# Local attention: the floor under the squared norms as a reduction over pairs

## What was changed

`ss` becomes a tile of pairs: place 0 of a pair takes the sum of squares, place 1 holds the constant 1e-24, filled once per phase. The floor is now a reduction over each pair with the maximum, from `ss` into a new tile `floor`, which ScalarE reads. The sums of squares wait for the reduction of the step before, since they write into `ss`, which that reduction reads.

```diff
-        ss = sb("ss", [S, 2 * WH])
+        ss, floor = sb("ss", [S, 2 * WH, 2]), sb("floor", [S, 2 * WH])
...
-                    nc.scalar.activation(rn[i][:, :], ss[:, :], ACT.Ln, scale=2.0 ** 32).then_inc(ln_done, 1)
+                    nc.scalar.activation(rn[i][:, :], floor[:, :], ACT.Ln, scale=2.0 ** 32).then_inc(ln_done, 1)
...
-            dve.wait_ge(tabled, 1)
+            nc.vector.memset(ss[:, :, 1], 1e-24).then_inc(tabled, 1)
+            dve.wait_ge(tabled, 2)
...
-                nc.vector.reduce_sum(ss[:, WH * j:WH * j + WH], sq[j][:, :, :], AX.X).then_inc(ss_done, 1)
+                    dve.wait_ge(ss_max, n)
+                nc.vector.reduce_sum(ss[:, WH * j:WH * j + WH, 0], sq[j][:, :, :], AX.X).then_inc(ss_done, 1)
...
-                    nc.vector.tensor_scalar(ss[:, :], ss[:, :], 1e-24, None, ALU.max).then_inc(ss_max, 1)
+                    nc.vector.tensor_reduce(floor[:, :], ss[:, :, :], AX.X, ALU.max).then_inc(ss_max, 1)
```

## The computation

```python
def l2norm(t):
    return t / jnp.clip(jnp.linalg.norm(t, axis=-1, keepdims=True), 1e-12)

q, k, v = (to_heads(q), to_heads(k), to_heads(v))   # 8 heads of 64
q = l2norm(q) * qs
k = l2norm(k) * ksc
q, k = rotary_xpos(q, k)
o = local_attention(q, k, v)                        # windows of 64, softmax
```

## The kernel as it stood

| what | value |
|---|---|
| time, median of 3 (lowest, highest) | 3722.03 us (3720.81, 3723.74) |
| profiled execution: its own time, span of its trace | 3730.87 us, 3729.1 us |
| busy over the span: PE, DVE, ACT, POOL | 83%, 74%, 68%, 35% |
| the same from 2400 to 2600 us, inside the first local attention | 89%, 87%, 85%, 48% |
| granted TensorE clock, mean of the span | 0.945 |
| chain that ended last: ACT, PE, DVE | 16%, 16%, 9% |
| chain that ended last, share of the floor (L2481) | 1% |
| VectorE, row maxima's bias 128x4 (L2489), mean of one | 163 ns |
| VectorE, reciprocal 128x4 (L2456), mean of one | 178 ns |
| VectorE, tensor_tensor 128x16 in another phase (L787), mean of one | 216 ns |
| ScalarE idle before all exponentials of the local attention (L2381) | 5.7 us |

### Profiler output for the unedited kernel

One profiled execution on the slowest core, in us unless ns is written; L12 is line 12 of the kernel. 1 busy time (PEld: TensorE's weight loads), 2 busy tenths in 40 slices (PEclk: granted clock), 3 DMA queues, 4 the chain that ended last, 5 costly groups with the idle time before them and its releaser, 6 DMA issues. The chain is left out here.

```text
span 3729.1 us, 79673 instructions
## 1 busy us (share of the span) xinstructions
PE 3083.3 (83%) x23892; PEld 2192.5 (59%) x23892; DVE 2761.7 (74%) x7214; ACT 2539.7 (68%) x5664; POOL 1309.0 (35%) x1671
## 2 busy tenths in 40 slices
PE   6759998777997387888886888888898898888888
PEld 3326777456887265666554566666654566666654
DVE  6866666754665766888787888888754888888766
ACT  6647776544665245777675888888754788888855
POOL 0011121574444112333333444444421444444433
PEclk8869998898999698999998999999999999999999
DMA  4123333332222644555422000000011000000021
GB/s 155 59 93 86 90 97 115 97 109 68 61 63 67 203 143 136 178 173 173 130 68 80 12 18 23 20 17 23 28 51 60 10 21 23 17 20 23 31 71 56
DMA packets 170819, 276.48 MB, mean 74 GB/s; under 512 B 26042, under 2 KB 100964, under 8 KB 169956
## 3 DMA queue, kind: packets, MB, share of 16 engines
q1 hardware_dynamic: 133876, 146.54, 13.5%
q0 software_dynamic: 36576, 117.92, 9.4%
q10 hardware_dynamic: 176, 9.58, 0.8%
HBM read 196.43 MB, written 87.11 MB: 76 GB/s over the span
## 5 line engine op out<-in xcount | busy, mean ns | idle before, releaser
L2257 POOL TENSOR_TENSOR window_P<-window_P,window_rec 128x512 f32<-128x512 f32 x256 | 265.7, 1038 | 573.3 <-DVE window_rec L2456 573.3
L2381 ACT ACTIVATE window_P<-window_pS,window_bias,window_rn 128x128 f32<-128x128 f32 x1024 | 371.7, 468 | 5.7 <-DVE window_bias L2489 2.8
L2265 POOL TENSOR_TENSOR window_rot<-window_A,window_B 128x512 f32<-128x512 f32 x256 | 326.0, 1273 | 133.4 <-DVE window_B L2443 133.4
L2318 PE MATMUL window_pS<-window_kTm,window_qT 128*128 128x256 f32 x1024 | 268.5, 385 | 0.0
L2452 DVE TENSOR_REDUCE window_total<-window_P 128x4 f32<-128x512 f32 x256 | 175.5, 686 | 108.8 <-ACT window_P L2381 108.8
L2411 ACT ACTIVATE window_PT<-window_pT 128x512 f32<-128x512 f32 x256 | 139.1, 596 | 171.5 <-PE window_pT L2328 171.5
L1750 DVE SCALAR_TENSOR_TENSOR moe_Hf<-moe_pU,moe_act_g 128x512 f32<-128x512 f32 x208 | 143.4, 689 | 141.0 <-PE moe_pU L1496 86.4
L1607 ACT ACTIVATE moe_act_g<-moe_pG 128x512 f32<-128x512 f32 x208 | 125.8, 605 | 153.0 <-PE moe_pG L1496 107.5
L2318 PEld LDWEIGHTS window_pS<-window_kTm,window_qT 128*128 128x128 f32 x1024 | 199.6, 195 | 36.9 <-issue 1.1
L1428 POOL DMA_INDIRECT expert_rows<-moe_y,moe_xt x144 | 150.4, 1044 | 169.4 <-ACT moe_y L1562 130.4
L809 DVE TENSOR_REDUCE cross_top<-cross_pS 128x4 f32<-128x308 f32 x256 | 121.6, 477 | 118.4 <-PE cross_pS L623 111.1
(11 more groups left out here) (370 smaller groups left out, 9841.5 us busy)
## 6 DMA issues: line engine op xcount, KB each, us to landing
cross_bias<-in_bias POOLq DMA_DIRECT2D x62, 616.0 KB, 4.9
geglu_x<-tokens SPq DMA_DIRECT2D x48, 256.0 KB, 2.8
expert_slots<-in_empty_slots ACTq DMA_DIRECT2D x1, 9360.0 KB, 33.6
moe_xt<-expert_slots SPq DMA_DIRECT2D x36, 260.0 KB, 2.8
cross_x<-tokens SPq DMA_DIRECT2D x32, 256.0 KB, 3.2
cross_xr<-tokens SPq DMA_DIRECT2D x32, 256.0 KB, 3.4
moe_X<-expert_rows SPq DMA_DIRECT2D x16, 512.0 KB, 4.6
ffn_x<-tokens SPq DMA_DIRECT2D x32, 256.0 KB, 2.7
```

The source lines that it names most:

```text
L2257: nc.gpsimd.tensor_tensor(P[i][:, h, :], P[i][:, h, :], rec[:, h].unsqueeze(2).to_broadcast([S, 4, S]), ALU.mult).then_inc(p_normed, 1)
L2265: nc.gpsimd.tensor_tensor(rot[j][i][:, :, :], A[j][:, :, :], Bm[j][:, :, :], ALU.add).then_inc(rot_done, 1)
L2318: last = nc.tensor.matmul(pS[j][:, 2 * c:2 * c + 2, :], qT[:, 2 * j + c, :], kTm[:, 2 * j + c, :, :], start=False, stop=(c == 1), skip_gro ...
L2381: nc.scalar.activation(P[i][:, h, :], pS[h // 4][:, h % 4, :], ACT.Exp, bias=bias[:, h:h + 1], scale=rn[i][:, h:h + 1]).then_inc(exp_done, 1)
```

## Measured

New time over old: 0.9975, so close to no change.

| | before | after | ratio (95% interval) |
|---|---|---|---|
| first comparison, 8 runs each, median | 3723.48 us | 3713.93 us | 0.9975 (0.9964 to 0.9986) |
| second comparison, 23 runs of before and 12 of after, median | 3723.09 us | 3719.84 us | 0.9986 (0.9978 to 0.9995) |

The change makes the kernel faster, by a quarter per cent in the first comparison and by 0.14% in the second (the quotient of the two medians alone would be 0.9991 there). In the page of the kernel after, VectorE's busy time over the span fell from 2761.7 to 2689.8 us, by 71.9 us, while the span fell by 15.4 us in the traced pair.

What follows compares the result with a forecast made beforehand. The prediction took the loop of ScalarE's exponentials and copies with TensorE's scores and transposes as the bound. Of 3.8 us reader idling, 2 us likely came off, plus two constant fills under 0.3 us: about 3720 us, range 3700 to 3727.

Steps and rivals of the forecast that it cites:

- the sum: Whole kernel: at most 3.8 us of readers' idle time, 2 us the likely share, plus two constant fills under 0.3 us.
- A full step is not limited by VectorE: Local attention's steady state, 10.02 us per sequence: ScalarE and TensorE form the loop; VectorE has about 1.1 us of slack.
- The rival of 3652 us: All 128 steps: VectorE is the limit everywhere, so 128 times 0.55 us come off; chance of any faster outcome 0.24.
- the chain of waits: Profile's attribution of 1% of the span to the old maximum's line, which the rival on the faster side believes.
- The operation's price: VectorE's maximum in each step: 755 ns held up by GpSimd; the reduction about 0.2 us, saving about 0.55 us.
- the size of the gain in the fill: Readers' five waits for the maximum, 3.8 us in all: at most that comes back, 2 us the likely share.
- The slower way: Each step: earlier score maxima read PSUM beside ScalarE's copies, lengthening its loop by 0.1 us, to 3735 us; slower 0.05.

## Afterwards

### Why the prediction was right in the main and short in the gain

The prediction said about 3720 us, likeliest no change within 0.2%, range 3700 to 3727. Measured were 3713.9 us against 3723.5 (ratio 0.9975, 0.9964 to 0.9986), and in a second comparison 3719.8 us against 3723.1 (ratio 0.9986, 0.9978 to 0.9995). The time is in the range. The gain was larger than the sum: by the first ratio it is beyond 0.2%, an outcome that had a chance of 0.24, by the second it is within. The sum allowed a gain of 3.8 us at most, which is 3718 us; that 3713.9 still lies in the range is owed to the width of the range and not to the sum.

**The main cause.** The gain comes from the first four steps of each of the two attention layers, in which the pipeline fills and the floor is still on the path. With the reduction over pairs in those eight places alone and the old one-source maximum in the other 120, the kernel took 3718.3 us (ratio 0.9981, 0.9972 to 0.9990); with the reverse assignment it took 3726.3 us (1.0007, 0.9998 to 1.0016). In the traces the first to the fourth logarithm took 32.3 and 30.3 us before and 27.8 and 28.0 us after, 6.7 us for both layers.

The smaller part is direct. The first logarithm waits 0.56 us less, ahead of where the fill is counted, and TensorE's two pauses behind it, for the key copy, last 1.57 us each instead of 2.04 to 2.27. A kernel with the reduction and 0.58 us of other work on VectorE, whose traced execution had no late fall of the clock, filled in 28.3 us in both layers: 0.5 and 0.3 us more than after the change.

The rest, 4.0 us in the first layer and 2.0 us in the second, goes with TensorE's granted clock. In every trace it is low round the first logarithm. In the kernel before it also falls later, 16 to 29 us behind that logarithm, from 2.4 to 1.2 GHz for some 3 us right behind such a pause, twice in the first layer and once in the second, and the four score matmuls take 1.92 instead of 1.03 us; in the kernel after no such late fall comes. What it costs is seen in one kernel that had the old operation in both fills: 32.2 us in its first layer and 28.3 in its second. Of these 4.0 us, 2.8 are in the two steps with a late fall. The other 1.2 are in the first step, where the clock was low for about 7 us instead of 3.5. That first low stretch is not tied to the change alone: one of the two traces of the kernel after had the long one too, and its fill took 28.9 us.

That the old load brings the late falls on is an association and not shown. All ten falls in eight traces stand behind pauses of 2.0 us or more, and none behind the twelve pauses of 1.55 to 1.57 us; but nine pauses of 2.0 us or more had no fall behind them. The kernel with 0.58 us of other work had a median of 3727.0 us (ratio 1.0002), as slow as before, while its trace, of one of its four faster executions (3722.0 us), has no late fall. Whether its seven slower ones (3725.2 to 3730.3 us) had them is not known.

**A full step is not limited by VectorE: right.** The prediction read a slack of 1.1 us between the old operation's end and ScalarE's logarithm, the first reader of the floor, and a loop of ScalarE and TensorE without VectorE. A full step takes 10.01 us with either operation, and 60 steps 600.3 us (599.5 us in a second trace of the kernel before). 71.9 us of VectorE's busy time left, and it turned into idle time before the next product with `rn` (0.15 us became 0.72). The rival of 3652 us, which took VectorE for the limit everywhere, fell: the chain of waits had put 1% of the span on this line although the reader started 1.1 us later.

**The operation's price: right.** The prediction took the old operation's 755 ns for a wait for GpSimd and the reduction for 0.2 us; it took 186 ns. The same old operation, issued when GpSimd's addition was all but done, took 174 ns. This is what the Trainium skill says in "SBUF — State Buffer", section "Who interferes with whom": a `tensor_scalar` can enter a mode that needs the port pair shared with GpSimd, and then whoever issued first keeps it for the whole instruction, whereas an instruction with at most one SBUF input outside these modes does not contend. Here the trace agrees on both: in a full step the old operation ended with the addition (2606.58 and 2606.56 us), and the reduction ran through it in 186 ns.

**The step that failed: the size of the gain in the fill.** The prediction bounded it by the reader's idle time for the floor, 3.8 us in five waits, and took 2 us. This idle time did fall, to 1.5 us, by 2.3 us. But the fills became shorter by 6.7 us, and by 5.5 us in the second pair of traces. A waiter's idle time bounds what a step gives back only if all other durations stay; here the matmuls of the fill took nearly twice their time where the clock fell (1.92 against 1.03 us for the four of the scores). Nothing in the sum looked at the granted clock of the fill.

**The slower way: absent.** The prediction feared that VectorE's row maxima, now earlier and beside ScalarE's copies, would lengthen these by 0.1 us a step. They did not: the two copies of `PT` took 1.08 us before and 1.09 us after.

**What stays open.** What beyond the length of the pause decides whether the clock falls; and why the first comparison gave 9.5 us and the second 3.3. Part of it is scatter that the change does not touch: in eight traces the attention's first load was issued anywhere from 2006.6 to 2012.6 us, and the kernels with and without the change are mixed in that order. Sixty full steps took 600.2 to 600.4 us in four of the traces and 599.4 to 599.5 us in the other four, and the kernel before is in both groups.

### What to carry to other kernels

Look at the fill of a pipelined stage apart from its full steps: an operation with slack in every full step can be on the path of the first few, and two kernels with half of the change each tell the two apart. Where a small VectorE operation takes several times what its like take and ends together with a GpSimd instruction, it is waiting; another form or another place cures it, but only the path says whether that is worth anything. Before summing a fill, read its granted clock: a delay of half a microsecond may come with several more by TensorE. And where a kernel's times lie in two clusters, one trace shows only one of them.

### What the hardware showed that was not expected

- The one-source maximum over 16 values per partition took 755 ns when it started 0.54 us into GpSimd's addition and 174 ns when it started 0.02 us before its end. GpSimd's addition kept its time: a median of 1273 ns in the kernel before and in the kernel after, 1276 ns with the old operation moved.
- The granted clock fell back to a mean of 0.66 over 5 us in a stage in which TensorE was busy 4.83 of the 7 us before, and stayed at 1.00 in another kernel in which it was busy 4.22 of 7 us.
- Right behind a pause of TensorE of 2.0 to 2.3 us the clock fell in 10 of 19 cases; behind one of 1.55 to 1.57 us it fell in none of 12.
- The same kernel, traced twice, had the clock low for about 3.5 us round the first logarithm in one trace and for about 7 us in the other, which cost 1.1 us in that step (9.18 and 10.31 us).
- VectorE's operations overlap at their ends: the 186 ns reduction costs 0.10 us from its start to the next one's.
